# A two-layer kernel: the recurrent mixer's steps after the input projection cut into two halves of the sequence, and all steps merged in a new order

**Profile.** How to read it: one execution, slowest core, us unless ns; L and a number is a source line. 1 busy time by engine, 2 the same in 40 slices (tenths; PEclk the granted TensorE clock), 3 DMA queues, 4 the chain that set the end, 5 groups by cost and what they waited for, 6 DMA issues and landing times.

```text
span 513.9 us, 7911 instructions
## 1 busy us (share of the span) xinstructions
PE 412.5 (80%) x2653; PEld 215.8 (42%) x2653; DVE 403.2 (78%) x836; ACT 258.2 (50%) x550; POOL 114.9 (22%) x151
## 2 busy tenths in 40 slices
PE   1945075586999968877889999999979789989996
PEld 1515044344654433342443444564332424253674
DVE  6296978677888999899999989989597778761363
ACT  1530021220587716417414678755659266849864
POOL 6900211111241305300410013421101101110230
PEclk9995567876899998999889999999999989999999
DMA  6200000058202840000000560302850000000002
GB/s 156 78 0 1 0 1 0 0 130 189 54 21 63 186 103 12 31 0 2 1 1 0 140 154 1 78 2 64 191 117 1 1 2 2 0 3 2 20 2 62
DMA packets 30343, 24.03 MB, mean 47 GB/s; under 512 B 4832, under 2 KB 30048, under 8 KB 30304
## 3 DMA queue, kind: packets, MB, share of 16 engines
q1 hardware_dynamic: 29792, 23.46, 19.0%
q10 hardware_dynamic: 512, 0.07, 0.1%
HBM read 6.67 MB, written 4.19 MB: 21 GB/s over the span
## 4 chain that ended last, share of the span: by engine, by line
PE 46%; DVE 33%; issue 10%; ACT 4%; POOL 3%; DMA 2%; SPq 1%; ACTq 0%; DVEq 0%; POOLq 0%
PE bank L1056 40%; DVE mx L974 8%; DVE my L974 5%; PE bank L1063 4%; DVE xn L809 3%; DVE xc L847 1%; DVE qr L884 1%; DVE bst L800 1%; DVE qa L878 1%; DVE bmax L874 1%; DMA Qs<-negm 1%; DVE hprod L923 1%; DVE qm L882 1%; DVE qr L886 1%; ACT probs L716 1%
## 5 line engine op out<-in xcount | busy, mean ns | idle before, releaser
L716 ACT ACTIVATE probs<-bank 128x512 f32<-128x512 f32 (+1 forms) x304 | 152.8, 601 | 54.9 <-PE bank L1056 53.5
L974 DVE TENSOR_REDUCE mx<-bank 128x1 f32<-128x512 f32 (+3 forms) x216 | 130.1, 662 | 20.3 <-PE bank L1056 19.5
L1056 PE MATMUL bank<-Ks,Qs 120*128 120x512 f16 (+3 forms) x384 | 99.7, 341 | 5.5 <-DMA Ks<-split_scratch 1.9
L1056 PE MATMUL bank<-Qs,Ks 121*128 121x512 f16 (+3 forms) x384 | 85.6, 332 | 7.4 <-DMA Qs<-negm 5.3
L1056 PE MATMUL bank<-probs,vaug 128*32 128x512 f32 (+3 forms) x768 | 82.2, 505 | 5.6 <-POOL probs L588 3.4
L588 POOL TENSOR_SCALAR_AFFINE_SELECT probs<-probs 128x512 f32<-128x512 f32 x64 | 42.3, 663 | 173.4 <-ACT probs L716 173.4
L1056 PEld LDWEIGHTS bank<-Qs,Ks 121*128 121x128 f16 x384 | 31.1, 98 | 74.4 <-ACT probs L716 21.4
L1056 PEld LDWEIGHTS bank<-Ks,Qs 120*128 120x128 f16 x384 | 37.7, 101 | 44.8 <-DVE mx L974 10.9
L1056 PE MATMUL bank<-mask_qk,identb 128*128 128x128 bf16 x256 | 51.7, 229 | 0.0
L974 DVE TENSOR_REDUCE my<-bank 128x1 f32<-128x384 f32 (+3 forms) x88 | 49.8, 634 | 2.3 <-PE bank L1056 2.0
L601 ACT COPY xT<-bank 128x512 f32<-128x512 f32 x16 | 9.4, 590 | 59.9 <-PE bank L1063 59.9
(11 more groups left out here) (160 smaller groups left out, 629.6 us busy)
## 6 DMA issues: line engine op xcount, KB each, us to landing
Qs<-rsplit SPq DMA_DIRECT2D x48, 128.0 KB
Ks<-rsplit SPq DMA_DIRECT2D x48, 128.0 KB
split_scratch<-split SPq DMA_DIRECT2D x24, 128.0 KB, 2.4
Qs<-split_scratch SPq DMA_DIRECT2D x16, 96.0 KB
Ks<-split_scratch SPq DMA_DIRECT2D x16, 96.0 KB
out_dram<-x SPq DMA_DIRECT2D x4, 256.0 KB, 2.3
x<-L_attn_x_dram SPq DMA_DIRECT2D x2, 256.0 KB, 3.2
cossin<-rotary_dram SPq DMA_DIRECT2D x1, 512.0 KB, 4.0
```

The source lines that it names most:

```text
L716: nc.scalar.activation(probs[k % 2][:, h0:h0 + nh, 0:w], src, ACT.Exp, scale=SCALE).then_inc(s_exp, 1)
L974: nc.vector.tensor_reduce(dst, src, AX, ALU.max).then_inc(s_mx, 1)
L1056: return nc.tensor.matmul(o, l, r, start=start, stop=stop)
```

**Timings so far.**

- time, median of 3: 513.88 us (511.31 to 514.28)
- the profiled execution: its own time / span: 515.68 us / 513.9 us
- mean granted clock of TensorE, share of full speed: 0.924
- PE (TensorE matmul) busy: 412.5 us, 80%
- DVE (VectorE) busy: 403.2 us, 78%
- ACT (ScalarE) busy: 258.2 us, 50%
- POOL (GpSimd) busy: 114.9 us, 22%
- chain that ended last: PE / DVE / issue: 46% / 33% / 10%

**Computes.**

```python
x = x + _L0_attn_ref(_layernorm(x), ...)   # recurrent mixer, below
x = x + _L0_ffn_ref(_layernorm(x), ...)    # silu(gate) * up, down; inputs and weights quantized to FP4 by blocks of 16
x = x + _L1_attn_ref(_layernorm(x), ...)   # 16 heads of 8 + 32 shared rotary features, causal
x = x + _L1_ffn_ref(_layernorm(x), ...)    # ternary weights, RMS norm, exact gelu

def _L0_attn_ref(x, ...):
    xz = jnp.einsum('btd,ed->bte', x, in_proj_w)          # 128 -> 2 * 256
    xs, z = jnp.split(xz, 2, axis=-1)
    xc = conv(xs, conv_w) + conv_b                        # depthwise over time, 3 taps: t-1, t, t+1
    x_dbl = jnp.einsum('btc,ec->bte', xc, x_proj_w)
    dt = jnp.einsum('btr,cr->btc', x_dbl[..., :dt_rank], dt_proj_w) + dt_proj_b
    gate = jax.nn.sigmoid(jnp.mean(dt, axis=-1))          # one gate per token
    # h_t = gate_t * h_(t-1) + (1 - gate_t) * xc_t, from zero
    _, ys = jax.lax.scan(step, h0, (gate.T, jnp.transpose(xc, (1, 0, 2))))
    y = ys * jax.nn.silu(z) + D_param * xc
    return jnp.einsum('btc,dc->btd', y, out_proj_w)       # 256 -> 128
```

**Change tried.** Convolution, drive, scan, gating and skip are issued per half `c` of 512 tokens, where they were issued over 1024. The scan of the second half starts from the last column of the first half's result in `drive`. The gating product is therefore written into `sz` instead of `drive`. The mixer's track goes through all steps of half 0, its output projection included, and then through those of half 1; only the `xs` projections of all tiles come ahead of both, since the convolution reads one column of the other half (and waits for both). The semaphores count halves: `part(b, c, ct)`. In batch 1, `z` and `logit` wait for the matching part of batch 0 and no longer for all of it.

`ORDER` is new throughout. In its first part, written as letter and count, it went

```diff
--- before.py
+++ after.py
...
 
 C = (0, 1)
 QUANT_PARTS = 5
-RINGS = dict(score=range(8), max=range(8), value=range(8), side=range(8))
 TRACKS = {"m": ("mixer0",), "n": ("mixer1",), "w": ("weights",), "a": ("front", 0, 0), "b": ("front", 0, 1), "c": ("front", 1, 0),
           "d": ("front", 1, 1), "e": ("ternary", 0, 0), "f": ("ternary", 0, 1), "g": ("ternary", 1, 0), "h": ("ternary", 1, 1),
           "s": ("attend",), "v": ("weigh",), "x": ("maxima",), "o": ("outs",)}
 ORDER = (
-    "mmmmmmmmmmmmmmmmmwmmmmmmmmmmmambaaabaaabbabbbbwwwwaawaaaaaaaaaaaaaaaabbaaaaaabwbbaabaaaaabbbbbbbbbbbxxxxxxbxxxxxxxxxxxbx"
-    "bbxxxxxssssbsbxxssssxvssxxxssxxvssvssbxxsvssxxsssssnnbvvsxxxssvsnbsbvvvsnnoosssxxsnsxxxsxvxxxssssbssbxnnnnbnnnvnssvssnnv"
...
+    "mmmmmmmmmmmwmmmmnnnmmmmmmmmmmmmmmnanammmmmmmmmaambaawbabbannnnnbbbwwwbnaaaaawaaaaaaaaaaaaannnwbaaaaabaaabbbbaaaaabbbbbbb"
+    "bbbbbxxxxxxxxnbbxxbbxxbxxxxxxxxxxxssssssssssbxxxxvsssxxxxbvssxvsssxvxsnnssxnnssssbnnvvsssxxxvbssnbvsvvssnoosxxsssssxxxxx"
...
 )
 
 
...
             out += [("mixer_weights",)]
         for ct in cts:
             out += [("xs", b, ct, c) for c in C]
-        out += [("conv", b, ct) for ct in cts]
-        out += [("z", b, ct, c) for ct in cts for c in C]
-        out += [("logit", b, c) for c in C]
-        for name in ("drive", "scan", "glu", "skip"):
-            out += [(name, b, ct) for ct in cts]
-        return out + [("mix", b, c) for c in C]
+        for c in C:
+            out += [("conv", b, c, ct) for ct in cts]
+            out += [("z", b, c, ct) for ct in cts]
+            out += [("logit", b, c)]
+            for name in ("drive", "scan", "glu", "skip"):
+                out += [(name, b, c, ct) for ct in cts]
+            out += [("mix", b, c)]
+        return out
 
     def front(self, b, c):
 
...
 
         return before(NS, u) + sum(v[0] <= p for v in SCORES[UNITS[u][1]])
 
+    def part(b, c, ct):
+
+        return (2 * b + c) * CT + ct + 1
+
     def seq(stage):
 
         return "ABCD".index(stage)
...
             for b in range(B):
                 if b == 1:
 
-                    sp.wait_ge(s_y, CT * B)
+                    sp.wait_ge(s_y, 2 * CT * B)
                     sp.dma_start(wt_raw[0].rearrange("p (n d) -> p n d", d=D), w_up.rearrange("(n p) d -> p n d", p=P)).then_inc(s_load["tern"], 16)
                     sp.dma_start(wt_raw[1], w_down).then_inc(s_load["tern"], 16)
                 for c in C:
...
                 link(nc.gpsimd.tensor_tensor(v, ss2[:, chunk], half_pos[:], ALU.pow))
                 nc.gpsimd.tensor_scalar(v, v, 1.0 / math.sqrt(F), RMS_EPS, ALU.mult, ALU.add).then_inc(s_rms2, 1)
 
-            def glu(b, ct):
+            def glu(b, c, ct):
                 if b == 0:
                     return
-                pool.wait_ge(s_scan, CT * b + ct + 1)
-                pool.wait_ge(s_sz, 4 * b + 2 * ct + 2)
-                nc.gpsimd.tensor_tensor(drive[:, ct, :], drive[:, ct, :], sz[:, ct, :], ALU.mult).then_inc(s_glu, 1)
+                h = slice(c * BANK, (c + 1) * BANK)
+                pool.wait_ge(s_scan, part(b, c, ct))
+                pool.wait_ge(s_sz, part(b, c, ct))
+                nc.gpsimd.tensor_tensor(sz[:, ct, h], sz[:, ct, h], drive[:, ct, h], ALU.mult).then_inc(s_glu, 1)
 
             n_round = [0]
 
...
                 src = bank[BANKS["xs", b, ct, c]]
                 act.wait_ge(s_xs, 4 * b + 2 * ct + c + 1)
                 if b:
-                    act.wait_ge(s_xc, CT * b)
+                    act.wait_ge(s_xc, 2 * CT * b)
                     act.wait_ge(s_mix, 2 * b)
 
                 nc.scalar.activation(xc[:, ct, half(c)], src[:], ACT.Identity, bias=cb[:, ct:ct + 1], scale=cw[:, ct, 1:2])
                 nc.scalar.copy(xs[:, ct, 1 + c * BANK:1 + (c + 1) * BANK], src[:]).then_inc(s_raw, 1)
 
-            def z_of(b, ct, c):
-                act.wait_ge(s_z, 4 * b + 2 * ct + c + 1)
+            def z_of(b, c, ct):
+                act.wait_ge(s_z, part(b, c, ct))
                 if b:
-                    act.wait_ge(s_glu, CT * b)
-
-                src = bank[BANKS["z", b, ct, c]][:]
+                    act.wait_ge(s_y, part(b - 1, c, ct))
+
+                src = bank[BANKS["z", b, c, ct]][:]
                 if b:
                     nc.scalar.activation(sz[:, ct, half(c)], src, ACT.Tanh).then_inc(s_tz, 1)
                 else:
...
                 src = bank[BANKS["logit", b, c]]
                 act.wait_ge(s_logit, 2 * b + c + 1)
                 if b:
-                    act.wait_ge(s_scan, CT * b)
+                    act.wait_ge(s_scan, part(b - 1, c, CT - 1))
 
                 nc.scalar.activation(gate[:, half(c)], src[:], ACT.Tanh, bias=gbias[:], scale=0.5).then_inc(s_tgate, 1)
 
...
                     ins = nc.vector.tensor_copy(vrep[:, ct, :], src[:, ct:ct + 1].broadcast_to((P, P)))
                 ins.then_inc(s_vrep, 1)
 
-            def conv(b, ct):
+            def conv(b, c, ct):
+                h = slice(c * BANK, (c + 1) * BANK)
                 dve.wait_ge(s_raw, 4 * b + 2 * ct + 2)
-                link(nc.vector.scalar_tensor_tensor(out=xc[:, ct, :], in0=xs[:, ct, 0:T], scalar=cw[:, ct, 0:1],
-                                                    in1=xc[:, ct, :], op0=ALU.mult, op1=ALU.add))
-                nc.vector.scalar_tensor_tensor(out=xc[:, ct, :], in0=xs[:, ct, 2:T + 2], scalar=cw[:, ct, 2:3],
-                                               in1=xc[:, ct, :], op0=ALU.mult, op1=ALU.add).then_inc(s_xc, 1)
-
-            def drive_of(b, ct):
-
-                dve.wait_ge(s_gates, 2 * b + 2)
-                dve.wait_ge(s_xc, CT * (b + 1))
-                nc.vector.scalar_tensor_tensor(out=drive[:, ct, :], in0=gate[:], scalar=1.0, in1=xc[:, ct, :],
+                link(nc.vector.scalar_tensor_tensor(out=xc[:, ct, h], in0=xs[:, ct, h], scalar=cw[:, ct, 0:1],
+                                                    in1=xc[:, ct, h], op0=ALU.mult, op1=ALU.add))
+                nc.vector.scalar_tensor_tensor(out=xc[:, ct, h], in0=xs[:, ct, c * BANK + 2:(c + 1) * BANK + 2], scalar=cw[:, ct, 2:3],
+                                               in1=xc[:, ct, h], op0=ALU.mult, op1=ALU.add).then_inc(s_xc, 1)
+
+            def drive_of(b, c, ct):
+
+                h = slice(c * BANK, (c + 1) * BANK)
+                dve.wait_ge(s_gates, 2 * b + c + 1)
+                dve.wait_ge(s_xc, part(b, c, ct))
+                nc.vector.scalar_tensor_tensor(out=drive[:, ct, h], in0=gate[:, h], scalar=1.0, in1=xc[:, ct, h],
                                                op0=ALU.subtract, op1=ALU.mult).then_inc(s_drive, 1)
 
-            def scan(b, ct):
-                dve.wait_ge(s_drive, CT * b + ct + 1)
-                nc.vector.tensor_tensor_scan(drive[:, ct, :], gate[:], drive[:, ct, :], 0.0, ALU.mult, ALU.add).then_inc(s_scan, 1)
-
-            def glu(b, ct):
+            def scan(b, c, ct):
+                h = slice(c * BANK, (c + 1) * BANK)
+                dve.wait_ge(s_drive, part(b, c, ct))
+                if c:
+                    dve.wait_ge(s_scan, part(b, c - 1, ct))
+                state = drive[:, ct, c * BANK - 1:c * BANK] if c else 0.0
+                nc.vector.tensor_tensor_scan(drive[:, ct, h], gate[:, h], drive[:, ct, h], state, ALU.mult, ALU.add).then_inc(s_scan, 1)
+
+            def glu(b, c, ct):
                 if b:
                     return
-                dve.wait_ge(s_scan, CT * b + ct + 1)
-                dve.wait_ge(s_sz, 4 * b + 2 * ct + 2)
-                nc.vector.tensor_tensor(drive[:, ct, :], drive[:, ct, :], sz[:, ct, :], ALU.mult).then_inc(s_glu, 1)
-
-            def skip(b, ct):
-                dve.wait_ge(s_glu, CT * b + ct + 1)
-                nc.vector.scalar_tensor_tensor(out=xc[:, ct, :], in0=xc[:, ct, :], scalar=dpar[:, ct:ct + 1],
-                                               in1=drive[:, ct, :], op0=ALU.mult, op1=ALU.subtract).then_inc(s_y, 1)
+                h = slice(c * BANK, (c + 1) * BANK)
+                dve.wait_ge(s_scan, part(b, c, ct))
+                dve.wait_ge(s_sz, part(b, c, ct))
+                nc.vector.tensor_tensor(sz[:, ct, h], sz[:, ct, h], drive[:, ct, h], ALU.mult).then_inc(s_glu, 1)
+
+            def skip(b, c, ct):
+                h = slice(c * BANK, (c + 1) * BANK)
+                dve.wait_ge(s_glu, part(b, c, ct))
+                nc.vector.scalar_tensor_tensor(out=xc[:, ct, h], in0=xc[:, ct, h], scalar=dpar[:, ct:ct + 1],
+                                               in1=sz[:, ct, h], op0=ALU.mult, op1=ALU.subtract).then_inc(s_y, 1)
 
             def residual(name, filled, done):
-                def part(b, c):
+                def add(b, c):
                     dve.wait_ge(filled, 2 * b + c + 1)
                     v = xtiles(b, c)
                     nc.vector.tensor_tensor(v, v, bank[BANKS[name, b, c]][:].rearrange("p (n d) -> p n d", d=D), ALU.add).then_inc(done, 1)
-                return part
+                return add
 
```

(69 more changed lines are left out.)

**After the run.** Run time went up by 1.8%.

The changed kernel takes 521.62 us (median of 4, 521.14 to 523.75) against 512.64 us for the kernel before (median of 4, 511.31 to 514.28): a ratio of 1.0178, 95% interval 1.013 to 1.0227, about 9 us more. The profiled execution took 521.14 us, its span is 519.4 us and its mean granted clock 0.921. The profiled execution of the kernel before took 515.68 us, 3 us over that kernel's median, so the two traces differ by 5.5 us only (spans of 519.4 and 513.9 us) where the medians differ by 9. Ratios here leave out executions more than 1.5% above the fastest of the same kernel.

A forecast was written before the change was run, and what follows sets the result against it. The prediction took VectorE to bound the kernel where the change acts first, the first mixer. It summed 513.9 - 3 (first mixer) - 4 (batch 1's moved work) to about 507 us, range 499 to 517.

The forecast's parts named there:

- The first mixer saves 3 us net: First mixer, VectorE: about 7.5 us of idle time removed, less halved instructions and 3 us of new waiting; net 3 us.
- 4.51 us gap: VectorE's idle time before the first mixer's convolution, waiting for the projected input; the 3.7 us weight quantization was to fit there.
- the 3.87 us wait for the output projection: VectorE's idle time in the first mixer during the output projection's first half; starting that half earlier was to remove it.
- Cutting costs 1.2 us per batch: Mixer: halving adds about a dozen VectorE instructions per batch, each cut near 0.1 us, 1.2 us per batch.
- Batch 1's work moved ahead of the attention gives 4 us: Some 8 us of batch 1's VectorE work moves from busy stretches to freer ones before the attention; half counted, 4 us.
- The attention keeps its work, and its new order is worth some microseconds either way: Attention, most of the span: same work, order merged anew, effect not costed, some microseconds either way.
- The strongest way to a slower end, 522 us: Batch 1's steps and halved mixer between attention steps wait at some thirty places: 522 us; slower by over 1%: 0.18.

**Why the prediction was wrong.**

The kernel became slower by 1.8% (512.64 to 521.62 us) where 507 us and a range of 499 to 517 were forecast.

**The main cause.** (A unit is one of the attention's 16 rounds of four heads and half a batch; the list is the order in which all engines take the steps; the ternary feed-forward goes by four quarters, each with up projections on TensorE and then one gelu on ScalarE.) The new list of steps behind the mixers, not the cut mixer, makes it slower. With the old list and the cut alone the kernel took 0.34% longer than before (interval 0.06 to 0.61%). With the uncut mixer and the old list up to the mixers' end, the new list behind it alone brought 1.86% (1.29 to 2.43%), as much as the whole loss. The loss shows behind unit 14's output: from there to the end both kernels with the whole new list behind the mixers take 67.0 and 67.5 us, and the four kernels with the old list behind unit 9 take 60.2 or 60.3. From the same steps done at unit 9's end, the new list took 167.6 us to the end and the old one 163.1: 2.7 us gained before unit 14's output, 7.2 us lost behind it. That is half of the 9 us, by these two traces.

**The deferred steps.** The best isolated piece of the list is the first ternary quarter, whose up projections and gelu ran in unit 11 and now run in unit 13 and between units 14 and 15. Deferring just eight steps of it in the old kernel brought 2.2%, so it is enough by itself in that setting. There the gelu stands in the chain: a table load of 1.28 us and the gelu of 1.91, ahead of the last unit's maxima, for which TensorE waited 3.93 us, and another table load before the first exp. In the changed kernel the same gelu has VectorE's row maxima beside it and costs little itself. What costs is the exp's table load and TensorE's slower work behind the maxima: the last unit's first exp comes 6.2 us behind them and not 3.1. Putting the eight steps back there shortened the end by 2.7 of the 7.2 us. Another 2.7 us lie behind the last unit's output and stayed at that: they go with the second quarter's gelu, whose table load came ahead of that output in the old list and comes behind it in the new one. No run moved that one alone. The Trainium skill, "ScalarE: Activation LUTs", section "What ACT_TABLE_LOAD costs", gives about 1283 ns for the load, and the trace agrees: 1283 ns each. The same section adds a drain of about 1380 ns for every switch; here the gelu starts 0.01 us behind the load (453.85 + 1.28 = 455.13, start 455.14), so the trace doesn't show that part.

**The clock's part.** TensorE, without work for 2.46 us ahead of the last unit's maxima transposition and busy 1.56 of 5 us, is granted half of its clock in the next 5 us, and 8 matmuls take 1.92 us, not 1.05. Over all executions, one minus the mean granted clock, times the span, came to 36.5 us for the kernel before, 41.6 us for the changed one and 44.1 us for the old kernel with the eight deferred steps. These differences of 5 to 8 us are upper bounds on what the clock cost, since TensorE isn't the limit everywhere, and how much of the loss is the clock and how much the waits that brought it down was not separated.

**Point by point:**

- *The first mixer saves 3 us net.* Wrong in sign, as far as it can be told: this term and the one on batch 1 were to save 7 us together, and the cut and the new list up to the mixers' end together cost 0.53% (0.28 to 0.77%), 2.7 us. Two steps failed. The quantization was to fit into a 4.51 us gap at its old 3.7 us; it took 7.5 us there, since GpSimd's memsets ran at the same time, and held the convolution back by 2.7 us. And the 3.87 us wait for the output projection did not go: VectorE adds the first half's residual ahead of the second half's convolution, and waited 3.55 us for it, then 1.95 us for the second half's. The second add came at 60.88 us, before at 51.01.
- *Cutting costs 1.2 us per batch.* About right: 0.34%, or 1.7 us, in all. (The sum took in one batch only.)
- *Batch 1's work moved ahead of the attention gives 4 us.* No gain is seen: with the new list up to the mixers' end the kernel took 515.29 us, with the old list and the cut alone 514.64. The work went only in part where it was said to be free. Of the two stretches that were to take it up, VectorE ran none of it in the one (60 to 75 us) and some 4 us in the other (90 to 105). In all, its steps held some 10 us of VectorE's time ahead of the attention, and the first maxima came 8.5 us later than with the cut alone. In an in-order stream the inserted step delays the one behind it.
- *The attention keeps its work, and its new order is worth some microseconds either way.* This was the decisive term, and it was left at zero. It cost about 1.3% of 1.8% (the rest of the list, by the difference of 1.0178 and 1.0053), or 6.3 us (515.29 to 521.62 us). The letters of the list could be read: the first gelu's place, between the last two units, was in the part of the change that the prediction didn't look at.
- *The strongest way to a slower end, 522 us.* The time came out there, but not by that way, so the number is luck. Batch 1's cut mixer between attention steps was put at blame; cutting with the old list cost 1.7 us, and about half of the loss came behind unit 9, more than 100 us after the last mixer step.

**What stays open.** Putting the eight steps back into the new list did not mend it: 525.6 us, with 2.7 us given back at the end and 6.3 us lost in unit 11. So the rest of the new list is built around their absence, and the deferral can't be undone alone. The share of the list between the mixers' end and unit 9 is uncertain: the new list up to unit 9 with the old one behind took 0.87% longer than the kernel before (0.44 to 1.29%), up to the mixers' end 0.53% (0.28 to 0.77%), and the intervals overlap. By the median of all its ten executions (518.47 us) the first of these is at 1.2%, and then only about a third of the loss lies behind unit 9.

**What to carry to other kernels.**

A work list for in-order engines is part of the kernel: read where the last long ScalarE function, its table loads and the last filler for TensorE stand, because the end has the least left to overlap: steps that moved there cost up to 7 us in these kernels. A milestone of one track (unit 14's output 1.8 us earlier in the trace) says nothing until the work left on the other tracks is compared too. And a gap on a busy engine may be filled only if the inserted step doesn't collide with another engine and nothing critical stands right behind it.

**What the runs showed of the hardware.**

- A VectorE instruction beside GpSimd's memsets took 2.78 us instead of 0.36 (128x384, one float32 input), another 1.20 instead of 0.36, while the two-input ones of the same quantization kept their 0.56 us. The Trainium skill, "SBUF — State Buffer", section "Who interferes with whom", has VectorE and GpSimd share a port pair, which one-input forms such as `tensor_scalar` can claim in their fast mode and which two-input ones need only against a GpSimd instruction that reads; the trace agrees, since the memsets only write. One two-input instruction (128x512) beside a GpSimd product that reads took 1.21 us instead of 0.75.
- Moved steps can slow what stays: with the eight steps deferred, units 11 to 14 of the old kernel took 95.2 us, not 90.0, at a granted clock of 0.88 and 0.91 in units 12 and 13 where it had been 1.00 and 0.95. Why the clock came down there is not shown by any run.
- Two kernels that have done the same steps can be 6 us apart (unit 5's end at 250.4 and 257.0 us, one execution each), while a short stretch repeats well: in four kernels with the same last steps, what stands behind unit 14's output took 60.2 or 60.3 us. Stretches say more than marks counted from the start.
- One and the same kernel (new list to unit 9, old behind) took 513.8 to 522.1 us over ten executions, with mean granted clocks of 0.933 and 0.918 at those two ends. Differences of 1% between step lists need many executions.
